# Folding the mixture, the query-key product and the column means into weights in a two-layer kernel of 32 batches

**Profiler page.** The page is one execution under the profiler, slowest core; times in us unless marked ns, Lnnn a source line. Parts: engine busy times, 40 slices in busy tenths (PEclk is TensorE's granted clock), DMA queues, the critical chain, the costliest instruction groups (busy, mean ns, idle before and its releaser), DMA issues. The chain is left out here.

```text
span 4524.4 us, 156185 instructions
## 1 busy us (share of the span) xinstructions
PE 3785.9 (84%) x55663; PEld 2730.2 (60%) x55663; DVE 3153.9 (70%) x10297; ACT 2281.5 (50%) x6822; POOL 1642.5 (36%) x2412
## 2 busy tenths in 40 slices
PE   5669999999999848988888888888888885677776
PEld 4646666666666535666666666666666664454454
DVE  5845555555555657998888888888888885555556
ACT  1336555555555435665565656555656551233331
POOL 1326666666666520222222222222222223333333
PEclk9979999999999989998898989899999996789896
DMA  4000000000000031122111211121122121000001
GB/s 97 0 0 1 1 0 0 0 0 0 0 0 1 9 66 28 32 41 44 41 37 35 44 41 39 32 44 41 30 42 44 41 44 51 2 0 0 0 0 38
DMA packets 344750, 109.36 MB, mean 24 GB/s; under 512 B 288184, under 2 KB 332752, under 8 KB 344144
## 3 DMA queue, kind: packets, MB, share of 16 engines
q1 hardware_dynamic: 336160, 97.34, 10.2%
q10 hardware_dynamic: 7984, 3.87, 0.4%
HBM read 53.96 MB, written 47.19 MB: 22 GB/s over the span
## 5 line engine op out<-in xcount | busy, mean ns | idle before, releaser
L632 POOL TENSOR_SCALAR soft_probs<-soft_probs,soft_inv 128x128 f32<-128x128 f32 (+1 forms) x1024 | 763.1, 763 | 416.6 <-DVE soft_inv L669 416.6
L1275 ACT COPY delta_featT<-delta_ps_f 128x512 f32<-128x512 f32 x1024 | 575.1, 616 | 577.2 <-PE delta_ps_f L1390 575.0
L1390 PE MATMUL delta_ps_f<-const_ident,delta_feat_k 128*128 128x128 f32 x2048 | 440.1, 298 | 241.7 <-issue 204.0
L728 ACT ACTIVATE soft_probs<-soft_ps_s,soft_neg_max 128x128 f32<-128x128 f32 (+1 forms) x1024 | 416.3, 421 | 304.8 <-DVE soft_neg_max L683 304.3
L1114 DVE SCALAR_TENSOR_TENSOR delta_feat_q<-delta_y_q 128x256 f32<-128x256 f32 x1024 | 472.9, 462 | 22.9 <-ACT delta_y_k L1301 22.8
L1121 DVE TENSOR_TENSOR delta_feat_k<-delta_y_k 128x256 f32<-128x256 f32 x1024 | 439.5, 429 | 0.0
L1213 DVE TENSOR_TENSOR delta_products<-delta_solved,delta_coeff 128x31 f32<-128x31 f32 (+15 forms) x992 | 355.8, 359 | 108.7 <-ACT delta_y_k L1301 55.4
L1390 PE MATMUL delta_ps_f<-const_ident,delta_feat_q 128*128 128x128 f32 x2048 | 411.8, 285 | 17.2 <-issue 17.2
L1390 PEld LDWEIGHTS delta_ps_f<-const_ident,delta_feat_k 128*128 128x128 f32 x2048 | 233.7, 145 | 315.1 <-issue 247.2
L1375 PE MATMUL delta_ps_j<-w_delta_qkvb,delta_hT 128*128 128x512 f32 x768 | 399.3, 630 | 0.5 <-ACT delta_hT L1292 0.5
L1211 DVE TENSOR_TENSOR delta_solved<-delta_solved,delta_products 128x31 f32<-128x31 f32 (+15 forms) x992 | 393.6, 397 | 3.5 <-PE delta_ps_f L1390 0.2
(11 more groups left out here) (266 smaller groups left out, 8529.7 us busy)
## 6 DMA issues: line engine op xcount, KB each, us to landing
scratch_gram<-delta_gram SPq DMA_DIRECT2D x256, 68.0 KB, 4.3
delta_lanes<-scratch_gram SPq DMA_DIRECT2D x32, 544.0 KB, 4.3
scratch_solved<-delta_solved SPq DMA_DIRECT2D x32, 512.0 KB, 5.1
delta_inverse<-scratch_solved SPq DMA_DIRECT2D x256, 64.0 KB, 2.2
scratch_before<-residual SPq DMA_DIRECT2D x32, 128.0 KB, 1.8
residual<-scratch_before SPq DMA_DIRECT2D x8, 512.0 KB, 10.5
scratch_after<-residual SPq DMA_DIRECT2D x256, 16.0 KB, 1.4
residual<-scratch_after SPq DMA_DIRECT2D x32, 128.0 KB, 2.1
```

Source lines behind the costliest of these rows:

```text
L632: pool.tensor_scalar(probs[w][:, i, cols], probs[w][:, i, cols], inv[w][:, i, j:j + 1], None, ALU.mult).then_inc(probs_ready, 1)
L728: mm = act.activation(probs[w][:, i, cols], halves(ps_s[g % 2])[:, i, cols], ACT.Exp, bias=neg_max[w][:, i, j:j + 1], accum_out=sums[w][:, ...
L1275: act.copy(featT[i][:, :, :].rearrange("p n (c s) -> p c n s", c=2)[:, :, :, 0:L], ps_f[i][:, :].rearrange("p (c n s) -> p c n s", c=2, s= ...
L1390: mm = pe.transpose(ps_f[i][:, at:at + P], feat[n][:, unit % RING, half, :], const["ident"][:, :])
```

**Timings so far.**

| what | us |
|---|---|
| median of 3 executions (lowest, highest) | 4521.35 (4517.3, 4523.68) |
| the profiled execution, and its span | 4526.19, 4524.4 |
| TensorE, VectorE, ScalarE, GpSimd busy in the span | 3785.9, 3153.9, 2281.5, 1642.5 |

**Task.**

```python
def layernorm(x):                         # before every stage
    return (x - mean(x)) / sqrt(var(x) + 1e-5)

def decayed_attention(x, Wk, bk, Wv, bv, Wq, bq, Wo, bo):
    k, v, q = x @ Wk.T + bk, x @ Wv.T + bv, x @ Wq.T + bq
    def step(state, kvq):                 # over the 256 rows
        k_t, v_t, q_t = kvq
        out_t = einsum('bij,bj->bi', state, q_t)
        state = 0.99 * state + 0.01 * einsum('bi,bj->bij', v_t, k_t)
        return state, out_t
    return scan(step, ...) @ Wo.T + bo

def ffn(x, W_r, W_k, W_v, mu_r, mu_k):    # the mixing stage
    x_prev = concatenate([zeros, x[:, :-1, :]], axis=1)
    xr = mu_r * x + (1 - mu_r) * x_prev
    xk = mu_k * x + (1 - mu_k) * x_prev
    r = sigmoid(xr @ W_r.T)
    return r * (square(relu(xk @ W_k.T)) @ W_v.T)

def sign_stage(x, weight):
    return x @ sign(weight).T
```

**Modification.**

- Set-up: `Wk` and `Wq` are multiplied into one matrix `a_qk`, with a column for the bias of the scores beside `a_ov`; `W_k` of the mixing stage is split into the part for the row itself (scaled by `mu_k`) and the part for the row before; the mean of its columns is taken from the sign matrix.
- Decayed attention: one projection `kT` in place of `qT` and `kT`; the scores are `kT` times the turned rows `xT`. The value projection has 129 columns per tile, and the masking is two operations of 256 and 128 columns which add that last column first.
- Mixing: `dx` and `xk` are gone. TensorE accumulates two 256-column products for the keys, from the turned rows and the same rows shifted by one. ScalarE writes a second, scaled copy `xs` of the turned rows, and VectorE forms `xr` in one operation from both. GpSimd adds to `residual`. The order on ScalarE and on TensorE is another.
- Sign stages: the rows are turned as they are, without normalisation, and the reciprocal root is applied when the product is added to `residual`, in two operations of 128 columns. The pipeline is one step shorter, the next batch is turned before the last one is multiplied, and TensorE's program is written out for all of its steps in place of a loop.

```diff
+            pe.matmul(ps[0][:, 2 * D:3 * D], g1T[:, :], raw_g2[:, :], start=True, stop=True)
+            pe.matmul(ps[0][:, 3 * D:4 * D], raw[:, 0, :], raw[:, 1, :], start=True, stop=True).then_inc(folded, 1)
+            pe.matmul(ps[1][:, 0:1], raw[:, 1, :], weight["a_bk"][:, :], start=True, stop=True)
+            pe.matmul(ps[1][:, 1:2], raw[:, 0, :], weight["a_bq"][:, :], start=True, stop=True)
+            pe.matmul(ps[1][:, 2:3], bk_wide[:, :], weight["a_bq"][:, :], start=True, stop=True)
+            pe.wait_ge(prepared, 4)
+            pe.matmul(ps[1][:, P:2 * P], mean_of[:, :], weight["sign"][:, :], start=True, stop=True).then_inc(folded, 1)
...
+            dve.tensor_scalar(weight["mix_nu_r"][:, :], weight["mix_mu_r"][:, :], -1.0, 1.0, ALU.mult, ALU.add)
...
+            dve.tensor_scalar(weight["sq_a"][:, 6, :], weight["sq_a"][:, 4, :], weight["mix_mu_k"][:, 0:1], None, ALU.mult).then_inc(prepared, 1)
+            dve.wait_ge(prepared, 4)
+            dve.tensor_tensor(weight["sq_a"][:, 4, :], weight["sq_a"][:, 4, :], weight["sq_a"][:, 6, :], ALU.subtract)
...
+            dve.tensor_tensor(weight["sign"][:, :], weight["sign"][:, :], ps[1][:, P:2 * P], ALU.subtract)
...
                 if live(3):
+                    dve.wait_ge(v_ready, count(s - 3))
                     dve.wait_ge(s_done, count(s - 3))
-                    dve.tensor_tensor(sm[1 - u][:, :, :], ps_s[:, 0:3 * P].rearrange("p (c t) -> p c t", c=3),
-                                      const["decay"][:, :].rearrange("p (c t) -> p c t", c=3), ALU.mult).then_inc(sm_ready, 1)
+                    dve.nop(nofuse=True)
+                    for j, cols in ((0, slice(0, S)), (1, slice(S, 3 * P))):
+                        dve.scalar_tensor_tensor(out=sm[1 - u][:, :, :].rearrange("p c t -> p (c t)")[:, cols], in0=ps_s[:, cols], scalar=vo[1 - u][:, j, D:C],
+                                                 in1=const["decay"][:, cols], op0=ALU.add, op1=ALU.mult).then_inc(sm_ready, 1)
                 if live(2):
                     dve.wait_ge(v_done, count(s - 2))
-                    dve.tensor_tensor(vo[u][:, :, :], ps_v[:, 0:S].rearrange("p (j d) -> p j d", j=TB),
-                                      weight["a_bov"][:, :].unsqueeze(1).broadcast_to([P, TB, D]), ALU.add).then_inc(v_ready, 1)
+                    dve.tensor_tensor(vo[u][:, :, :], ps_v[:, 0:TB * C].rearrange("p (j d) -> p j d", j=TB),
+                                      weight["a_bov"][:, :].unsqueeze(1).broadcast_to([P, TB, C]), ALU.add).then_inc(v_ready, 1)
...
-                    act.wait_ge(qk_done, count(s - 2))
+                    act.wait_ge(k_done, count(s - 2))
                     if begun(s - 4):
                         act.wait_ge(s_done, count(s - 4))
-                    act.activation(qT[u][:, :], ps_qk[:, 0:S], ACT.Identity, bias=weight["a_bq"][:, 0:1]).then_inc(qk_ready, 1)
-                    act.activation(kT[u][:, :], ps_qk[:, S:2 * S], ACT.Identity, bias=weight["a_bk"][:, 0:1]).then_inc(qk_ready, 1)
+                    act.activation(kT[u][:, :], ps_k[:, 0:S], ACT.Identity, bias=weight["a_bqk"][:, 0:1]).then_inc(k_ready, 1)
                 if live(1):
                     act.wait_ge(xt_turned, count(s - 1))
                     if begun(s - 3):
-                        act.wait_ge(v_done, count(s - 3))
+                        act.wait_ge(s_done, count(s - 3))
                     act.copy(xT[1 - u][:, :], ps_x[:, 0:S]).then_inc(xt_ready, 1)
             pipelined(act, B, LAG, step)
...
-                    pe.matmul(ps_s[:, 0:S], kT[1 - u][:, 0:P], qT[1 - u][:, :], start=True, stop=True)
-                    pe.matmul(ps_s[:, S:S + P], kT[1 - u][:, P:S], qT[1 - u][:, P:S], start=True, stop=True).then_inc(s_done, 1)
+                        pe.wait_ge(sm_ready, count(s - 4, 2))
+                    pe.matmul(ps_s[:, 0:S], kT[1 - u][:, 0:P], xT[1 - u][:, :], start=True, stop=True)
+                    pe.matmul(ps_s[:, S:S + P], kT[1 - u][:, P:S], xT[1 - u][:, P:S], start=True, stop=True).then_inc(s_done, 1)
                 if live(2):
                     pe.wait_ge(xt_ready, count(s - 2))
                     if begun(s - 3):
-                        pe.wait_ge(qk_ready, count(s - 3, 2))
-                    pe.matmul(ps_qk[:, 0:S], wq, xT[u][:, :], start=True, stop=True)
-                    pe.matmul(ps_qk[:, S:2 * S], wk, xT[u][:, :], start=True, stop=True).then_inc(qk_done, 1)
+                        pe.wait_ge(k_ready, count(s - 3))
+                    pe.matmul(ps_k[:, 0:S], weight["a_qk"][:, :], xT[u][:, :], start=True, stop=True).then_inc(k_done, 1)
                     if begun(s - 3):
                         pe.wait_ge(v_ready, count(s - 3))
-                    pe.matmul(ps_v[:, 0:D], xT[u][:, 0:P], weight["a_ov"][:, :], start=True, stop=True)
-                    pe.matmul(ps_v[:, D:2 * D], xT[u][:, P:S], weight["a_ov"][:, :], start=True, stop=True).then_inc(v_done, 1)
...
+                if live(4):
+                    x = tiles(residual, s - 4)
+                    pool.wait_ge(gated_ready, count(s - 4))
+                    pool.nop(nofuse=True)
+                    pool.tensor_tensor(x, x, gated[u][:, :, :], ALU.add).then_inc(added, 1)
...
-            dve.wait_ge(zeroed, 2)
+            dve.wait_ge(zeroed, 4)
 
             def step(s, u, live):
                 if live(0):
                     ln_stats(dve, tiles(residual, s), stats, mv, ln_done, s)
-                if live(1):
-                    dve.wait_ge(xt_ready, count(s - 1))
-                    if begun(s - 2):
-                        dve.wait_ge(mixed, count(s - 2, 2))
-                    dve.tensor_tensor(dx[:, :], xT[1 - u][:, 1:1 + S], xT[1 - u][:, 0:S], ALU.subtract).then_inc(dx_ready, 1)
                 if live(4):
-                    x = tiles(residual, s - 4)
                     dve.wait_ge(o_done, count(s - 4))
                     dve.wait_ge(gate_ready, count(s - 4))
-                    if begun(s - 5):
-                        dve.wait_ge(added, count(s - 5, 2))
-                    dve.tensor_tensor(gated[:, :, :], gate[u][:, :].rearrange("p (j d) -> p j d", j=TB),
-                                      ps_o[u][:, 0:S].rearrange("p (j d) -> p j d", j=TB), ALU.mult).then_inc(added, 1)
+                    if begun(s - 6):
+                        dve.wait_ge(added, count(s - 6))
+                    dve.tensor_tensor(gated[u][:, :, :], gate[u][:, :].rearrange("p (j d) -> p j d", j=TB),
+                                      ps_o[u][:, 0:S].rearrange("p (j d) -> p j d", j=TB), ALU.mult).then_inc(gated_ready, 1)
                 if live(1):
-                    dve.wait_ge(dx_ready, count(s - 1))
+                    dve.wait_ge(xs_ready, count(s - 1))
                     if begun(s - 3):
                         dve.wait_ge(r_done, count(s - 3))
-                        dve.wait_ge(k_done, count(s - 3))
-                    for out, mu in ((xr, "mix_mu_r"), (xk, "mix_mu_k")):
-                        dve.scalar_tensor_tensor(out=out[1 - u][:, :], in0=dx[:, :], scalar=weight[mu][:, 0:1],
-                                                 in1=xT[1 - u][:, 0:S], op0=ALU.mult, op1=ALU.add).then_inc(mixed, 1)
-                if live(4):
-                    dve.wait_ge(added, count(s - 4, 2, 1))
-                    dve.tensor_tensor(x, x, gated[:, :, :], ALU.add).then_inc(added, 1)
+                    dve.scalar_tensor_tensor(out=xr[1 - u][:, :], in0=xT[1 - u][:, 1:1 + S], scalar=weight["mix_mu_r"][:, 0:1],
+                                             in1=xs[1 - u][:, 0:S], op0=ALU.mult, op1=ALU.add).then_inc(mixed, 1)
...
         @block.scalar
         def _(act):
             def step(s, u, live):
+                if live(1):
+                    act.wait_ge(xt_turned, count(s - 1))
+                    if begun(s - 3):
+                        act.wait_ge(mixed, count(s - 3))
+                        act.wait_ge(k_done, count(s - 3))
+                    act.copy(xT[1 - u][:, 1:1 + S], ps_x[1 - u][:, 0:S]).then_inc(xt_ready, 1)
+                    act.activation(xs[1 - u][:, 1:1 + S], ps_x[1 - u][:, 0:S], ACT.Copy, scale=weight["mix_nu_r"][:, 0:1]).then_inc(xs_ready, 1)
                 if live(3):
                     act.wait_ge(kr_ready, count(s - 3))
                     if begun(s - 5):
                         act.wait_ge(o_done, count(s - 5))
                     act.activation(ka[1 - u][:, :], kr[1 - u][:, :], ACT.Square).then_inc(ka_ready, 1)
-                if live(1):
-                    act.wait_ge(xt_turned, count(s - 1))
-                    if begun(s - 3):
-                        act.wait_ge(mixed, count(s - 3, 2))
-                    act.copy(xT[1 - u][:, 1:1 + S], ps_x[1 - u][:, 0:S]).then_inc(xt_ready, 1)
-                if live(2):
-                    act.wait_ge(r_done, count(s - 2))
-                    if begun(s - 4):
-                        act.wait_ge(added, count(s - 4, 2))
```

(120 more changed lines are left out.)

47 lines of the change are left out of this document (26 added, 21 removed).

**Predicted.** Mixing was taken as bound by VectorE's ordered program, then by the wait for GpSimd's power; sign by TensorE's waits for ScalarE. 39 + 35 - 4 = 70 us off 4521 gives 4451 us, 8 in 10 between 4425 and 4488.

**After the run.** New time over old: 0.976, so faster.

The changed kernel takes 4412.86 us (median of 4 executions, 4406.64 to 4420.35), the kernel before 4522.52 us beside it. The ratio is 0.976, with a 95% interval of 0.9742 to 0.9779: 110 us less, where 70 were forecast, and outside the forecast range.

What follows compares the result with a forecast made beforehand.

Steps and rivals of the forecast that it cites:

- the named stages: Two mixing stages, 39 us less over 64 batches, and two sign stages, 35 us less over 64 batches.
- a loss of 4 elsewhere: Decayed attention loses 2 us, VectorE's masking becoming two operations; set-up loses 2 us to additional products.
- The untouched stages stay as they are: Softmax, delta and rotary attention, whose code is unchanged: forecast difference 0 us each.
- the wait for the power ends last: Mixing: VectorE's normalisation waits for GpSimd's power, formerly hidden, now limiting the step to 2.9 us, 0.6 us less.
- GpSimd's add to cost nothing: Mixing: the residual add moved from VectorE to GpSimd comes after the power; no cost was counted for it.
- the third removed operation: Mixing: residual add, taken from VectorE to GpSimd; with difference and key mixture, over 1.2 us of VectorE's operations.
- the idle time of TensorE goes: Sign stages: turning the next batch first removes TensorE's 0.54 to 0.61 us wait for ScalarE's copy; 0.55 us a batch.
- the decayed attention would gain nothing: Decayed attention: TensorE loses a 256-column product, VectorE's masking gains 0.2 us; 3 us a batch stay, 2 us loss counted.
- The set-up was forecast 2 us longer: Set-up before the stages: its additional products cost 2 us more.

**Why the prediction was wrong in size, and what it had right.**

**Faster, and by the named stages: right.** The prediction counted 39 us for the two mixing stages, 35 for the two sign stages and a loss of 4 elsewhere, 70 in all. The stages that the change touches gave 31.4 us in mixing and 41.9 in sign, and with the set-up (2.5 us less) and the attention (0.7 us more) 75 us. With the instruction layout of the delta attention held as it was before, by idle instructions ahead of it, the changed kernel took 4425.1 us beside 4500.7 us of the kernel before: 75.6 us, within 6 us of the 70 forecast. The size of that part was right; as told below, some of the reasons were not.

**The untouched stages stay as they are: the step that failed.** The sum held nothing for them. The delta attention, whose code is the same, went from 2144.6 to 2101.3 us, 43 us and the largest item of the 116 by which the traced span fell (34 of 110 by the median times). The main cause of what the forecast missed is where TensorE's instructions lie: the changed stages ahead of it moved the delta attention's loop by 60 places within the 256-instruction stretches in which its program is fetched. The kernel before with 60 idle instructions on TensorE ahead of that loop, and nothing else changed, took 4467.2 us beside 4500.7: 33 of the missing 40 us. With idle instructions on the other engines too it took 4469.4 us, no more gain, so it is TensorE's place and not that of another engine. Nearly all of the rest is the changed stages' own surplus, 75.6 us in place of 70. At each of 12 jumps back to the loop's start TensorE stood 4.72 us and, 18 instructions later, 1.44 us more; after the change 4.05 us and no second stall, and a turn of the loop fell from 129.8 to 126.3 us. About 1 us more of a turn is not idle time but TensorE's pace: the granted clock falls to 0.50 at the stall, and from 4 to 8 us after the loop's first matmul its mean was 0.58 before and 0.99 after the change.

The Trainium skill, in "Runtime: NRT & Kernel Launch", section "Instruction fetch mechanics", says that programs are refilled in 16 KiB blocks of 256 instructions and that a taken branch breaks the sequential prefetch. The traces agree, with 16384-byte packets at each turn of the loop. The same section calls the cost of crossing such a boundary "mostly hidden"; here, just behind the branch, it was a stall of 1.2 to 2.1 us (means of three kernels) at every jump, and the measurement decides.

**A first account of the place was too simple.** With 8 idle instructions, which put the loop's start just behind a multiple of 256 of the program file, the kernel took 4534.6 beside 4524.3 us: no gain, and the second stall came after 11 instructions of the loop and not 18. The end of the stretch is a fixed place some 11 instructions behind that multiple. With 24, just behind the true end, the second stall was gone, but only 12 us were won. One reason is that the jump's fetch still took 1.74 us against 1.20 with 60, which lengthened the stall at the jump by 0.8 us; another 1.4 us of each turn is not explained. The stall at the jump goes with the length of that fetch, from 3.7 us at 1.2 to 4.7 us at 1.9. In the traces the fetch was long where another packet had begun less than 1.2 us before it; that this is the cause was not tried by itself.

**Mixing, "the wait for the power ends last": right in every other batch, and its size right by luck.** The forecast was 2.9 us a batch: 2.29 us from VectorE's statistics to the end of GpSimd's reciprocal root (the power), and 0.60 for VectorE's normalisation behind it. The measurement was 2.98 after 3.50, but both terms were off. The power ended 2.00 to 2.06 us after the statistics began, as it now took 0.71 us in place of 0.89; and the normalisation behind it took 0.97 us and not 0.60 while GpSimd added beside it. Of these two errors one hid the other. In every other batch the normalisation began 0.04 us after the power. In the batches between, it began 0.13 us after it; in the first stage what ended last there was the way of the turned rows, through both of ScalarE's copies, to the mixture (VectorE stood 0.40 us for the second copy), and in the second stage power and mixture ended within 0.1 us of each other. The prediction held GpSimd's add to cost nothing because it comes after the power: it overlapped VectorE's longest operation instead. With the add back on VectorE a batch took 2.81 us and the two stages 12 us less together. So the gain of mixing comes from the difference and the key mixture that VectorE no longer forms, and the third removed operation took some of it back. The Trainium skill, in "Trainium Architecture — The Big Picture", section "What this means for kernel authors", says that VectorE and GpSimd contend for a shared port pair; the lengthened normalisation agrees. The stages gained 15.7 us each, about 32 times the 0.52 us of a batch.

**Sign, "the idle time of TensorE goes": right in size, not in what the steady stage shows.** A batch of 2.18 us was forecast to become about 1.6 and became 1.62 to 1.65. With TensorE's order put back and all else as changed, a batch took 2.18 us and a stage 73.1 us in place of 55.9 or 54.7, so the order of turning and multiplying is 17 to 18 of the 20 to 22 us a stage. But the idle time did not go: TensorE stood 0.64 to 0.69 us in a batch after and 0.57 before, and waited 38 us in both stages together after 36. Near the beginning of each stage, with the clock still at 0.50, it ran for a few us in the new order without a pause, 1.28 us a batch (two batches begin their multiplication at 3740.57 and 3741.85 us); there the clock rose to 1.00, the matmuls halved, and TensorE waits again, now mostly for VectorE, which is busy 7.8 of 10 us. In the old order the wait for ScalarE's copy came between half-speed matmuls in every batch, and the clock never rose. The 3 to 4 us a stage beyond the forecast are not in the pace of a batch: with the order put back, at nearly the same pace as before, a stage was still 3 us shorter than before. The pipeline is one step shorter there, which was not in the sum.

**Attention and set-up.** That the decayed attention would gain nothing was right: one projection fewer took TensorE from 9.66 to 8.56 busy of 10 us, VectorE went from 9.1 to 9.5 in the mean, and the stage took 106.7 after 106.0 us. The set-up was forecast 2 us longer and was 2.5 us shorter; TensorE's wait there for the loads fell from 41.4 to 37.4 us. What made the loads land earlier was not tried.

**What to carry to other kernels.**

Split a surprising result by stage before explaining it: the largest item of this one lay in code that the change did not touch, and no reasoning on the changed operations could have found it. A long loop's time can hang on how many instructions stand ahead of it; hold that layout fixed with idle instructions in a place where the engine waits anyway, and only then credit the change. A sum can come out right with two wrong terms in it, so check each term against the trace. When an operation is moved from VectorE to GpSimd, look at what VectorE runs at the same time, not only at how busy GpSimd is.

**What the runs showed of the hardware that was not expected.**

- The place of a 5184-instruction TensorE loop within its 16384-byte fetches moved a turn between 125.2 and 128.4 us on one chip and between 126.3 and 130.3 us on chips on which the kernel before was slower, about 3%. The fetch at the jump took 1.20 us in the mean where the packet ahead of it had begun 1.6 us or more before, and 2.00 us where it had begun less than 0.7 us before.
- The ends of the stretches in TensorE's program were 11 to 12 instructions behind the multiples of 256 of its file.
- GpSimd's 256-column add (0.79 us) stretched two 128-column normalisations of VectorE from 0.60 to 0.97 us.
- With a pause of 0.54 us between half-speed matmuls in each batch of 2.2 us the granted clock stayed at 0.50 through a whole stage. In another order, in which TensorE ran without a pause at 0.50 from 3738.8 us on, it rose at 3742.3 us and stayed at 1.00, although TensorE then paused 0.64 to 0.69 us in each batch of 1.62 us.
- After the stall of about 4 us at a jump the granted clock was 0.50 to 0.60 in the mean of the next 4 us; with a second stall of 1.2 to 2.1 us behind it, it was still 0.57 to 0.61 in the 4 us after that, and 0.89 to 0.99 without one.
- The kernel before took 4500.7 us on two chips and 4522 to 4524 on others, 0.5%, more than the spread on each. By the traces most of it was VectorE's wait for a round trip of data through DRAM, 0.6 us longer in each of 32 batches.
